# A perceiver block on eight cores: order of the query bias products, queue of one load, and linear-attention projections with tokens on partitions

**Profile.** How to read it: one execution, slowest core, us unless ns; L and a number is a source line. 1 busy time by engine, 2 the same in 40 slices (tenths; PEclk the granted TensorE clock), 3 DMA queues, 4 the chain that set the end, 5 groups by cost and what they waited for, 6 DMA issues and landing times.

```text
span 108.3 us, 2421 instructions; the slowest of 8 cores (104.5 to 108.3 us)
## 1 busy us (share of the span) xinstructions
PE 99.5 (92%) x936; PEld 86.4 (80%) x936; DVE 55.1 (51%) x163; ACT 60.7 (56%) x138; POOL 76.0 (70%) x73
## 2 busy tenths in 40 slices
PE   4974999999999999999997996999999999999990
PEld 2434989877898898887873866999999999999990
DVE  0350259888959689670326554157663134422431
ACT  4110048776467698998504883149978667852320
POOL 5300045999999793989996959707939999998200
PEclk9999999999999999999999997699999999999998
DMA  2899958995999999830899920006967800000001
GB/s 56 148 300 316 245 100 162 92 233 170 345 319 316 356 344 337 330 129 0 289 269 266 388 104 6 0 0 208 408 259 232 303 2 0 6 0 0 0 3 48
DMA packets 5277, 19.18 MB, mean 177 GB/s; under 512 B 1041, under 2 KB 2834, under 8 KB 3474
## 3 DMA queue, kind: packets, MB, share of 16 engines
q1 hardware_dynamic: 5122, 19.03, 57.6%
q10 hardware_dynamic: 144, 0.00, 0.1%
HBM read 18.90 MB, written 0.13 MB: 176 GB/s over the span
## 4 chain that ended last, share of the span: by engine, by line
PE 76%; DVE 10%; DMA 8%; ACT 2%; issue 2%; SPq 0%
DMA wq<-in_wqT 8%; PE ps L957 7%; PE ps L959 7%; PE ps L958 7%; PE ps L1239 6%; PE ps L1233 6%; PE ps L1234 6%; PE ps L1026 4%; PE ps L1061 4%; DVE qu_l L733 4%; PE ps L985 4%; PE ps L1130 3%; PE ps L1075 3%; PE ps L1249 3%; PE ps L966 2%; PE ps L1029 2%
## 5 line engine op out<-in xcount | busy, mean ns | idle before, releaser
L495 POOL TENSOR_TENSOR fw_l<-fw_raw,fw_h 128x768 fp32r<-128x768 f32 (+2 forms) x30 | 50.4, 1708 | 10.0 <-ACT fw_h L522 10.0
L522 ACT ACTIVATE fw_h<-fw_raw 128x768 fp32r<-128x768 f32 (+2 forms) x30 | 22.1, 791 | 0.0
L931 DVE TENSOR_TENSOR hT_l<-ps,hT_h 128x384 fp32r<-128x384 f32 (+1 forms) x10 | 5.3, 530 | 16.1 <-ACT hT_h L522 16.1
L1233 PE MATMUL ps<-fw_h,x_h 128*128 128x384 f32 (+1 forms) x38 | 13.4, 354 | 0.0
L1234 PE MATMUL ps<-fw_l,x_h 128*128 128x384 f32 (+1 forms) x38 | 12.6, 332 | 0.0
L966 PE MATMUL ps<-ident 128*128 128x512 f32 (+3 forms) x24 | 10.6, 561 | 1.6 <-POOL ident L440 1.6
L1239 PE MATMUL ps<-fw_h,x_l 128*128 128x384 f32 (+1 forms) x38 | 9.7, 335 | 0.0
L647 ACT ACTIVATE sg<-ps,lnt 128x384 f32<-128x384 f32 (+1 forms) x10 | 5.5, 555 | 7.1 <-PE ps L1239 7.0
L966 PEld LDWEIGHTS ps<-ident 128*128 128x128 f32 x24 | 5.4, 243 | 4.8 <-issue 2.9
L560 ACT ACTIVATE ps<-ps,mx 128x257 f32<-128x257 f32 x16 | 7.1, 447 | 2.8 <-DVE mx L753 2.1
L957 PE MATMUL ps<-fw_h,hT_h 128*128 128x256 f32 (+1 forms) x28 | 8.2, 293 | 0.0
(11 more groups left out here) (155 smaller groups left out, 242.2 us busy)
## 6 DMA issues: line engine op xcount, KB each, us to landing
fw_raw<-in_ffn SPq DMA_DIRECT2D x9, 1152.0 KB, 10.0
ct<-in_ctxT SPq DMA_DIRECT2D x4, 258.0 KB, 12.5
wq<-in_wqT SPq DMA_DIRECT2D x1, 1024.0 KB, 8.3
wk<-in_wk SPq DMA_DIRECT2D x1, 1024.0 KB, 10.4
cn<-in_ctx SPq DMA_DIRECT2D x4, 256.0 KB, 14.2
wv<-in_wvT SPq DMA_DIRECT2D x1, 1024.0 KB, 15.7
wo<-in_woT SPq DMA_DIRECT2D x1, 1024.0 KB, 13.1
lw<-in_lwT SPq DMA_DIRECT2D x1, 1024.0 KB, 15.2
```

What stands on the lines that cost most here:

```text
L495: nc.gpsimd.tensor_tensor(fw_l[s][:, w], fw_raw[s][:, w], f32(fw_h[s][:, w]), ALU.subtract).then_inc(fw_low, 1)
L522: return nc.scalar.activation(dst, src, ACT.Identity)
L1233: mm(dst, x3_h[:, kc, :], weights(fw_h, kc), start=kc == 0, stop=False)
```

**Old kernel.**

| what | value |
|---|---|
| profiled execution | 109.99 us |
| span of core 1, the slowest | 108.3 us |
| spans of the other cores | 104.5 to 107.8 us |
| mean granted TensorE clock, core 1 / lowest of the others | 0.980 / 0.984 |
| busy of the span: TensorE, its weight loads, VectorE, ScalarE, GpSimd | 92%, 80%, 51%, 56%, 70% |
| share of the chain that ended last: TensorE, VectorE, DMA, ScalarE | 76%, 10%, 8%, 2% |
| load of the query weights (`wq`) in that chain | 8% |
| filler products (L966) in all | 24, 10.6 us busy, mean 561 ns |

**Task.**

```python
# 1: cross attention, 16 heads of 64, over ctx (32, 257, 256)
q, k, v = ln(x) @ Wq.T + bq, ctx @ Wk.T + bk, ctx @ Wv.T + bv      # by heads
x = x + softmax(q k^T / 8) v @ Wo.T + bo

# 2: causal linear attention, 16 heads of 16, phi(z) = softplus(z) + 1e-6
xn = ln(x)
qf, kf, v = phi(xn @ Wq.T), phi(xn @ Wk.T), xn @ Wv.T
# step by step over 32 tokens: kv += kf v^T; z += kf
out_t = (qf . kv) / (qf . z + 1e-6)
x = x + out @ Wo.T

# 3: mixture of 8 experts (top 2, F = 352) plus a shared SwiGLU MLP of width 704
x = x + moe(ln(x)) + shared(ln(x))
```

**Patch.**

- TensorE does `bias_by_heads` ahead of the first `fold`, waiting for each half of the queries as it needs it, and the transposed bias (`qb_turned`) is awaited ahead of the second fold; VectorE does `query_bias` first. The bank of the bias products changes from 0 to 7.
- The key bias `bk` is loaded from ScalarE's queue instead of SyncE's.
- Linear attention: the transposed rows are centred and not scaled; the inverse root scales after the projections. The query and key projections are products of 256 columns with tokens on partitions, so that the features are transposed back by four TensorE transposes before the scores. The epsilon is added when the transposes are copied. ScalarE makes the key copies and the scaled values and keeps `x2`; VectorE makes both parity copies of the queries. The centring on GpSimd falls away.
- Fillers: `norm` 8 to 4, `features` 3 to 0, `mask`, `copy`, `center` 1 to 0, `divide` 2 to 1. The pieces of weights that ScalarE splits are placed otherwise around this stage.

```diff
...
-WARM = {"start": 9, "query_weights": 6, "norm": 8, "features": 3, "mask": 1, "divide": 2, "copy": 1, "center": 1}
+WARM = {"start": 9, "query_weights": 6, "norm": 4, "features": 0, "mask": 0, "divide": 1, "copy": 0, "center": 0}
 SOFT_CAP = 40.0
 SCALE = 1.0 / 8.0
...
         ps = ctx.enter_context(nc.psum_tensor("ps", [P, 8, 512], F32))
         Q_BANK = (4, 0)
         FOLD_BANK = (((4, 5), (6, 7)), ((1, 2), (3, 0)))
-        QB_BANK = 0
+        QB_BANK = 7
         S_BANK = 4
         PT_BANK, U_BANK = (1, 2), (3, 0)
         ATT_BANK = ((4, 5), (6, 7))
-        O_BANK, LIN_BANK, V_BANK = 1, (6, 7), 5
+        O_BANK, LIN_BANK, V_BANK, QF_BANK, KF_BANK = 1, (6, 7), 5, (4, 7), 6
         SC_BANK, PV_BANK, Y_BANK = 0, (4, 5), 6
         ROWS_BANK = ((0, 3), (2, 5), (4, 5))
         OT_BANK, LOG_BANK, DOWN_BANK = (7, 0), 7, 6
...
                 sp.dma_start(cn_last[:, b], a["ctx"][b, NK - 1].partition_broadcast(P)).then_inc(cn_ld[b], 16)
             load_ct(0)
-            sp.dma_start(bk_sb[:], a["bk"]).then_inc(ld["bk"], 16)
             load_ct(1)
             load_cn(0)
             spread_last(0)
...
                 rows = causal[T * b:T * b + T, :]
                 st.link(nc.gpsimd.affine_select(out=rows, in_=rows, compare_op=ALU.is_ge, fill=0.0, base=0,
                                                 pattern=[[1, T]], channel_multiplier=-1))
+            st.link(nc.gpsimd.memset(feature_eps[:], EPS))
             assert st.n == ALL_MASKS, st.n
             pool.wait_ge(ld["bk"], 16)
...
             split_cn(3)
             pool.wait_ge(ld["gate"], 16)
             split(gate_h[:], gate_l[:], gate[:], gate_ready, 0)
-            for c in range(3):
-                low(c)
-            pool.wait_ge(rows_kept, 1)
-
-            pool.wait_ge(xT_made, 2 * KC)
-            nc.gpsimd.tensor_tensor(xn[:], x2[:], mv[:, 1, 0:1].broadcast_to([P, D]), ALU.subtract
-                                    ).then_inc(x2_centred, 1)
-            for c in range(3, CHUNKS):
+            for c in range(CHUNKS):
                 low(c)
...
             act.dma_start(bq_sb[:], a["bq"]).then_inc(ld["bq"], 16)
+            act.dma_start(bk_sb[:], a["bk"]).then_inc(ld["bk"], 16)
             nc.scalar.preload_act_table_set("natural_log_exp_and_others")
             act.wait_ge(masks, EPS_READY)
...
                 high(2, i)
             guess(1)
             copy_rowsT(1)
+            act.wait_ge(xn_ready, 2 * KC)
+            copy(x2[:], ps[:, O_BANK, 0:D]).then_inc(rows_kept, 1)
             high(3, 0)
-            high(3, 1)
             for et in range(KC):
...
                 nc.scalar.activation(rest, rest, ACT.Exp).then_inc(soft_exp, 1)
                 act.wait_ge(soft_exp, et + 1)
                 nc.scalar.activation(soft[:, et, :], rest, ACT.Ln, bias=1.0).then_inc(soft_log, 1)
+            act.wait_ge(masks, ALL_MASKS)
+
+            def key_features(et):
+                act.wait_ge(featT_made, 2 * et + 2)
+                nc.scalar.activation(kf[:, et, :], ps[:, KF_BANK, et * P:(et + 1) * P], ACT.Identity,
+                                     bias=feature_eps[:]).then_inc(kf_ready, 1)
+
+            key_features(0)
             act.wait_ge(v_made, 1)
-            act.wait_ge(masks, PADS)
-            copy(vaug[:, :, 0:LD], ps[:, V_BANK, 0:D].rearrange("p (h e) -> p h e", e=LD)).then_inc(v_ready, 1)
-            act.wait_ge(q_soft, 2)
-            act.wait_ge(parity_ready, 1)
-            for j in range(2):
-                nc.scalar.activation(qp[:, 1, j, :], ps[:, LIN_BANK[1], 2 * P:3 * P], ACT.Identity,
-                                     scale=parity[:, j:j + 1]).then_inc(qp_ready["scalar"], 1)
+            act.wait_ge(ln_root, 2)
+            nc.scalar.activation(vaug[:, :, 0:LD], ps[:, V_BANK, 0:D].rearrange("p (h e) -> p h e", e=LD),
+                                 ACT.Identity, scale=lnt[:, 1, 1:2]).then_inc(v_ready, 1)
+            key_features(1)
+            high(3, 1)
             high(3, 2)
-            for i in range(2):
-                high(4, i)
+            high(4, 0)
             act.wait_ge(oT_made, 1)
             copy(oT[:, 0, :], ps[:, OT_BANK[0], 0:P]).then_inc(oT_ready["scalar"], 1)
             for kc in range(KC):
                 act.wait_ge(yT_made, kc + 1)
                 copy(x3_h[:, kc, :], ps[:, ROWS_BANK[2][kc], 0:P]).then_inc(x3_high, 1)
             guess(2)
+            high(4, 1)
             high(4, 2)
-            high(5, 0)
             act.wait_ge(log_shift, 1)
             nc.scalar.activation(rl[:, 1, :], rl[:, 0, :], ACT.Exp, accum_out=rsum_e[:]).then_inc(log_exp, 1)
...
             act.wait_ge(ln_root, 3)
             silu(0)
+            high(5, 0)
             high(5, 1)
             silu(1)
             for c in range(2, CHUNKS - 1):
...
                 dve.wait_ge(exp_done, t + 1)
                 V.reciprocal(rsum[:, 0, t:t + 1], psum_e[:, 0, t:t + 1]).then_inc(rsum_ready, 1)
+            query_bias()
             fold_low(0, 0, 0)
             fold_low(0, 0, 1)
-            query_bias()
             fold_low(0, 1, 0)
             fold_low(0, 1, 1)
             fold_low(1, 0, 0)
...
                                     bank3(ATT_BANK[half][i], HP)[:, 0:4],
                                     bv_sb[:, heads, None].broadcast_to([P, 4, HALF]), ALU.add).then_inc(att_ready, 1)
             dve.wait_ge(o_made, 1)
-            layernorm(1, ps[:, O_BANK, 0:D])
-            V.tensor_copy(x2[:], ps[:, O_BANK, 0:D]).then_inc(rows_kept, 1)
+            moments(1, ps[:, O_BANK, 0:D])
+            for w in halves():
+                V.tensor_scalar(xn[:, w], ps[:, O_BANK, w], mv[:, 1, 0:1], None, ALU.subtract).then_inc(xn_ready, 1)
+            half_variance(1)
             copy_rowsT(1)
+            inverse_root(1)
+            root_1 = lnt[:, 1, 1:2]
             def cap(et):
                 dve.wait_ge(lin_made, et + 1)
-                V.tensor_scalar(ps[:, LIN_BANK[et], 2 * P:4 * P], ps[:, LIN_BANK[et], 0:2 * P], SOFT_CAP, None, ALU.min
-                                ).then_inc(capped, 1)
+                V.tensor_scalar(ps[:, LIN_BANK[et], 2 * P:4 * P], ps[:, LIN_BANK[et], 0:2 * P], root_1, SOFT_CAP,
+                                ALU.mult, ALU.min).then_inc(capped, 1)
             def features(et):
                 dve.wait_ge(soft_log, et + 1)
-                z = ps[:, LIN_BANK[et], 0:2 * P]
-                V.scalar_tensor_tensor(kf[:, et, :], soft[:, et, P:2 * P], EPS, z[:, P:2 * P],
-                                       ALU.add, ALU.max).then_inc(kf_ready, 1)
-                V.scalar_tensor_tensor(ps[:, LIN_BANK[et], 2 * P:3 * P], soft[:, et, 0:P], EPS, z[:, 0:P],
-                                       ALU.add, ALU.max).then_inc(q_soft, 1)
+                V.scalar_tensor_tensor(feat[:, et, :], ps[:, LIN_BANK[et], 0:2 * P], root_1, soft[:, et, :],
+                                       ALU.mult, ALU.max).then_inc(feat_ready, 1)
+
+            def parity_queries(et):
+
+                dve.wait_ge(featT_made, 2 * et + 2)
+                V.scalar_tensor_tensor(qp[:, et], ps[:, QF_BANK[et], None, 2 * P:3 * P].broadcast_to([P, 2, P]), EPS,
+                                       parity[:, :, None].broadcast_to([P, 2, P]), ALU.add, ALU.mult
+                                       ).then_inc(qp_ready, 1)
             def masked(et):
                 dve.wait_ge(masks, ALL_MASKS)
...
             cap(0)
             cap(1)
             features(0)
+            features(1)
             dve.wait_ge(parity_ready, 1)
-            dve.wait_ge(q_soft, 1)
-            V.tensor_tensor(qp[:, 0], ps[:, LIN_BANK[0], None, 2 * P:3 * P].broadcast_to([P, 2, P]),
-                            parity[:, :, None].broadcast_to([P, 2, P]), ALU.mult).then_inc(qp_ready["vector"], 1)
-            features(1)
+            parity_queries(0)
+            parity_queries(1)
             masked(0)
             masked(1)
             for et in range(KC):
...
             def bias_by_heads():
                 pe.wait_ge(bkd_ready, 1)
-                pe.wait_ge(q_ready, 2)
                 for t in range(QT):
+                    pe.wait_ge(q_ready, t // 2 + 1)
                     for f in range(HT):
                         hp, rows = 2 * t + f // 2, slice(DK * (f % 2), DK * (f % 2) + DK)
                         ins = mm(ps[T * f:T * f + T, QB_BANK, P:2 * P], bkd[rows, hp * T:(hp + 1) * T], q[rows, hp, :],
                                  start=t == 0, stop=t == QT - 1)
                 ins.then_inc(qb_made, 1)
+            bias_by_heads()
             pe.wait_ge(ld["wk"], 16)
             fold(0, 0)
-            bias_by_heads()
+
+            pe.wait_ge(qb_turned, 1)
             fold(0, 1)
             fold(1, 0)
-
-            pe.wait_ge(qb_turned, 1)
             fold(1, 1)
             for t in range(QT):
                 scores_first(t)
...
             pe.wait_ge(ld["lw"], 16)
             pe.wait_ge(xT_ready["scalar"], 2)
             for et in range(KC):
```

(48 more changed lines are left out.)

**Estimate beforehand.** In both changed stretches TensorE was taken to wait on a chain of short steps and be busy behind them. The terms +0.2 - 1.1 - 0.2 + 0.6 - 0.4 = -0.9 us gave 108.2 us, between 106.5 and 109.8 us.

**Effect.** Run time went up by 1.4%.

The change made the kernel slower: the ratio of its time to that of the kernel before is 1.0136, with a 95% interval of 1.0084 to 1.0188. Its three undisturbed executions took 110.14, 110.41 and 110.70 us, against 108.71 and 109.13 us.

A forecast was written before the change was run, and what follows sets the result against it.

The forecast's parts named there:

- The early stretch: From the query products to the first scores: bias products (1.08 us) go ahead of the first fold; counted as +0.2 us.
- The load of the key bias was not awaited on the path.: Early stretch: no step on the path waited for the key bias load; its move got no term of its own.
- rows centred without waiting for the scale: Linear attention: without the scale the rows start at 56.7 us instead of 57.79 us, behind the moments; -1.1 us.
- wide projections: Linear attention: query and key projections in wide products save about 0.2 us.
- transposes back: Linear attention up to the numerators: feature pass, two transposes, a copy and VectorE's parity copies cost +0.6 us.
- fillers behind the division gone: Linear attention, after the division: the fillers go, worth 0.4 us.
- Behind them TensorE is busy to the end, so an earlier start of the experts is kept.: Behind both changed stretches: TensorE is busy to the end, so time gained before the experts stays gained; no separate size.
- the uncertain term: TensorE's granted clock: fewer idle stretches or fewer fillers could move it either way; not in the sum.
- a possible gain: Numerators on core 1: if the 1.05 us idle stretch disappears, about 2 us more come back on that core.
- a possible loss: Fewer fillers: idle stretches between transposes and copies could bring the clock's fall about on every core.
- Its named way to the other side: Linear attention: clock at half for some 4 us of TensorE work costs 2 us, giving 110.3 us; no separate chance given.

**Why the prediction was wrong.**

The forecast was 108.2 us, a gain of 0.9 us, with up to 109.8 us in its range. The kernel got slower, by the ratio 1.0136 (1.0084 to 1.0188), and took 110.1 to 110.7 us.

**Main cause of the measured outcome.** On one core the change gains next to nothing, and the time is that of the slowest of eight cores, on more of which TensorE's granted clock now falls to half for a while. Cores without a fall ended at 105.5 to 105.6 us in the mean, and those of the kernel before at 105.6 to 105.9 us. Cores with a mean clock between 0.96 and 0.99 were 27 of 92 with the change and 21 of 186 before; when both kernels were run again side by side on one chip they were 14 of 48 and 4 of 62. There the slowest core of an undisturbed die (a group of four cores) ended at 108.4 us in the mean of 11 dies with the change and at 107.0 us in the mean of 12 before. A fall at the start cost 1.6 us (19.0 instead of 17.4 us up to the first attended product), a stop of 0.5 us or more inside the numerators with the fall behind it 1.8 to 3.4 us on the four profiled cores that had one.

In all three executions first timed, one to three cores had fallen, and they were the slowest, at 108.4 to 108.9 us. In the only recorded execution of the changed kernel without a fallen core it took 108.71 us; the kernel before took 108.23 and 108.28 us without, and 109.9 to 110.8 us with one or more. The first two undisturbed times of the kernel before, 108.71 and 109.13 us, are low among these: in nine of its eleven other undisturbed executions a core had fallen. So a good part of the 1.4% is luck of the few executions compared. Over all undisturbed executions, on several chips, the means are 110.2 us (six with the change) and 109.8 us (13 before), and at equal state of the clock the change costs 0.2 us (means with a fallen core, 110.5 and 110.3 us) to 0.5 us (108.71 against 108.23 us, without).

**The early stretch, counted as +0.2 us.** The stretch itself came out as nothing in the mean, near enough, but two effects were missed. With the bias products first, the first attended product comes 17.4 us behind the first query product on every core. Before it took 17.0 to 17.3 us on four cores, but 18.1 and 18.25 us on two: two steps of VectorE on 128x16 elements took 0.86 to 1.03 and 1.19 us there beside instructions of GpSimd, instead of 0.17 us. The mean is 17.4 us too.

**"The load of the key bias was not awaited on the path."** True of the wait, but the load has another effect. On ScalarE's queue its packets travel with those of the query weights (on one core up to 10.4 us, with the first query product at 10.9 us), and the first query product starts at 9.32 us in the mean of 64 cores instead of 8.84 us in the mean of 24. That is half a microsecond which the sum put at nothing. The load can't simply go back: with the load alone put back on SyncE's queue the bias products wait for it, and the kernel took 110.8 to 111.6 us.

**Linear attention, counted as -1.1 us (rows centred without waiting for the scale), -0.2 (wide projections), +0.6 (transposes back) and -0.4 us (fillers behind the division gone).** The mechanism was right up to its end: the first projection came 1.13 us earlier, from there to the scores it took 0.65 us more (the forecast had 0.4 us), and the rest gave 0.2 us. Together this is 0.7 us less up to the first product for the residual rows. The last filler (`center`) was wrongly counted as a gain: the first gate of the experts follows the first product for the residual rows by 5.27 us with and without it, so the experts hang on the layer norm of those rows, not on the products behind the filler.

**"Behind them TensorE is busy to the end, so an earlier start of the experts is kept."** This step failed. The change also moved the pieces of weights that ScalarE splits, and two now stand between the first two gates. The second gate starts 1.95 us behind the first instead of 1.22 us, and from the residual rows to the last product it takes 35.50 us instead of 35.06 us. With the pieces put back where they were it took 35.1 us. The diff shows the move, and the forecast gave it no term. So on cores that keep their clock +0.5 us at the start, -0.7 us in linear attention and +0.4 us in the experts stand where the forecast had -0.9 us; the slowest core is decided by the clock. The ends of the cores without a fall (105.5 to 105.6 against 105.6 to 105.9 us) show less of this sum, probably because late starters are among those that fall and so drop out of the mean.

**The clock, named as the uncertain term.** This step failed too, and it made the outcome: the forecast saw the fall on one core, set a possible gain against a possible loss, and gave it no term in the sum. Its named way to the other side, half clock in linear attention and 110.3 us, has the measured time but only in part the place, so that the number fits is in part luck: on the core that set the time of the profiled execution the clock fell at the start. The runs show three things that come ahead of falls.

First, more waiting between products: with nothing but the thinner fillers put into the kernel before, TensorE idled 1.41 us ahead of the projections, and 23 of 40 cores fell.

Second, the early part: with nothing but the bias products first and the key bias load moved, the kernel before took 109.7 to 111.3 us and 10 of 48 cores fell, against 4 of 62 without. Both profiled falls stood in the query products. In all runs falls at the start came only on cores that began these products at 9.94 us or later, 8 of 16 (of 80 undisturbed profiled cores), and 15 of the 16 had the load moved.

Third, the idle stretch of 1.05 us inside the numerators, which the forecast hoped to lose, goes with the loading of instructions. Where a 16 KB packet of that queue started 6.45 us or more behind the output product, on four of 36 profiled cores of the changed kernel and its variants with the thin fillers, TensorE stopped for 0.5 to 1.0 us in the numerators, and the clock fell: two cores level up to there ended at 109.7 and 106.2 us. With the load of one chunk of expert weights held back, the packet started 2.8 to 3.8 us behind it and the stop was gone on all eight cores. With the fillers of before put back into the changed kernel, the stops became more frequent (4 of 6 cores) and the kernel took 112.3 us. The Trainium skill (Runtime: NRT & Kernel Launch, "Instruction fetch mechanics") says that instructions are refilled in 16 KiB blocks over a DMA queue of the sequencer's own while it executes. The trace agrees: the packets of this queue have 16,384 bytes.

**What stays open.** How the falls outside the profiled executions divide between the start and linear attention was not recorded, so their shares in the slowdown are open. With the stop taken away 9 of 44 cores still fell, the kernel took 110.0 to 111.3 us, and the kernel before had 12 of 70 and 109.9 to 110.8 us on that chip. With the order of the bias products alone put back the changed kernel took 108.4 to 110.5 us with only 3 fallen cores of 30; this is not explained, and may be chance.

**What to carry to other kernels.**

Add up a change per core, and then ask what it does to the slowest of the cores: where a short wait can bring TensorE's clock down, fewer fillers or a shorter stage can leave every undisturbed core as fast and the time longer. Count moved work of another engine (here ScalarE's weight pieces) as a term of its own, at the place where it lands, and count an earlier event only if the next stage hangs on it. Beside a long run of tiny products, look whether the loading of instructions has to share the DMA engines with large loads.

**What the runs showed of the hardware.**

- TensorE's granted clock fell to 0.50 behind idle stretches of 0.5 to 1.4 us (once 0.2 us) in linear attention; not always: stops of 0.75 and 0.65 us in the denser stage of before brought no fall. At the start it fell behind waits of 1.9 to 3.0 us on eight cores, and did not behind one of 3.05 us.
- 128 products of 32x32 run in 1.6 us. Where a 16 KB instruction packet started late, TensorE stopped in them for 0.2 to 1.2 us, which the profile calls "issue"; with the packet early it did not.
- A VectorE step on 128x16 f32 elements in SBUF took 0.17 us alone and up to 1.30 us when it started inside a GpSimd TENSOR_TENSOR, ending with it. The Trainium skill (GPSIMD Engine Reference, "Specifications") says that GpSimd's interfaces to SBUF are shared with VectorE, with contention for instructions in a 2-port mode or with two SBUF inputs. The second of the two steps has two SBUF inputs, and its 1.19 to 1.30 us agree. The first has one and took up to 1.21 us; whether it ran in such a mode no run shows.
- A load of 4 KB, most of it 128 packets of 32 bytes, moved to a second queue beside a load of 1 MB went with a start of the first product 0.5 us later (9.32 against 8.84 us).
